# Turning the normalised tokens by transposing DMA transfers instead of TensorE transposes

## The diff under test

The transposes and the copies are taken out. SyncE issues eight transposing DMA transfers a step, one for each tile and half, 128 x 384 fp16 each, from `zh` and `zl` straight to `nT`; each pair waits for the tile's low half. They stand ahead of the load of the tokens of step s+3 in SyncE's order. On TensorE the logits of step s+1 (`log_of`) move from ahead of the key projections to directly behind the gather (`picked`); VectorE's `logits` and `sigmoid` and ScalarE's `score_exp` move forward with them. The PSUM tile `turn_ps` is halved, since only the scatter matrix is still turned through it.

```diff
@@ -1234,7 +1234,7 @@
         eh, el = a.sb("rows_high", [P, D], F16), a.sb("rows_low", [P, D], F16)
         hb = a.sb("h_out", [P, 2, TILES, D], F32)
 
-        A = a.ps("turn_ps", [P, 2, TOK], F16)
+        A = a.ps("turn_ps", [P, TOK], F16)
         ring = [a.ps(f"proj_ps{n}", [P, TOK]) for n in range(2)]
         XY = a.ps("chain_ps", [P, 2, TOK])
         X, Y = XY[:, 0, :], XY[:, 1, :]
@@ -1275,7 +1275,7 @@
         bn_done, stats_done, pool_chain, rstd_done, r2_done = (
             sem(n) for n in ("bn_done", "stats_done", "pool_chain", "rstd_done", "r2_done"))
         h0_done, zh_done, zl_done = sem("h0_done"), sem("zh_done"), sem("zl_done")
-        nT_done, nTe_done = sem("nT_done"), sem("nTe_done")
+        nT_in = sem("nT_in")
         log_done, lgb_done, lgc_done, sexp_done, diag_done, sg_done = (
             sem(n) for n in ("log_done", "lgb_done", "lgc_done", "sexp_done", "diag_done", "sg_done"))
         r_done, cmp_chain, rank_chain, rank_done = (
@@ -1291,6 +1291,7 @@
         e_done, eh_done, el_done = sem("e_done"), sem("eh_done"), sem("el_done")
         t_done, h_done = sem("t_done"), sem("h_done")
         NKV = KC + TILES
+        ZT = 16 * 2 * TILES
         ORDER = (K, V, Q, M, O)
         flags = lambda s: (s >= 1, 0 <= s < STEPS, s + 1 < STEPS, s + 2 < STEPS)
 
@@ -1312,10 +1313,22 @@
                 sp.dma_start(brow[:, n, :], row(t)).then_inc(brow_in, 16)
             sp.dma_start(xin[:, 1], x1_v[1]).then_inc(x_in[1], 16)
 
+            def turn(s):
+
+                reach(sp, t_done, TILES * (s - 2))
+                for t in range(TILES):
+                    c = slice(P * t, P * t + P)
+                    sp.wait_ge(zl_done, TILES * s + t + 1)
+                    for n, of in enumerate((zh, zl)):
+                        sp.dma_start_transpose(out=nT[:, s % NB, :, n, c], in_=of[:, s % NB, t, :]).then_inc(nT_in, 16)
+
+            turn(0)
             for s in range(-1, STEPS + 1):
                 if s >= 1:
                     sp.wait_ge(h_done, TILES * s)
                     sp.dma_start(h_v[s - 1], hb[:, (s - 1) % 2]).then_inc(h_st[(s - 1) % 2], 16)
+                if s + 2 < STEPS:
+                    turn(s + 2)
                 if 2 <= s + 3 < STEPS:
                     sp.wait_ge(h0_done, TILES * (s + 2))
                     sp.dma_start(xin[:, (s + 3) % 2], x1_v[s + 3]).then_inc(x_in[(s + 3) % 2], 16)
@@ -1381,12 +1394,6 @@
                 s_.activation(zh[:, s % NB, t, :], h0[:, s % 4, t, :], ACT.Copy, scale=r2[:, t:t + 1])\
                     .then_inc(zh_done, 1)
 
-            def nT_out(s, k):
-                act.wait_ge(nT_done, KC * s + k + 1)
-                if k == 0:
-                    reach(act, t_done, TILES * (s - 2))
-                s_.copy(nT[:, s % NB, k], A[:]).then_inc(nTe_done, 1)
-
             def score_exp(s):
                 act.wait_ge(lgb_done, s + 1)
                 s_.activation(ex[:], lgb[:], ACT.Exp, scale=-1.0).then_inc(sexp_done, 1)
@@ -1411,7 +1418,7 @@
             def scatter_out(s):
                 act.wait_ge(cT_done, s + 1)
                 reach(act, t_done, TILES * s)
-                s_.copy(cT[0:ROWS, :], A[0:ROWS, 0, :]).then_inc(cTe_done, 1)
+                s_.copy(cT[0:ROWS, :], A[0:ROWS, :]).then_inc(cTe_done, 1)
 
             def q_high(s):
                 act.wait_ge(q_done, s + 1)
@@ -1444,17 +1451,13 @@
             def body(s):
                 tail, main, proj, norm = flags(s)
                 prev, nx, ah = s - 1, s + 1, s + 2
-                if proj:
-                    nT_out(nx, 0)
                 if main:
                     picked_high(s)
                 if proj:
-                    nT_out(nx, 1)
+                    score_exp(nx)
                 if main:
                     q_high(s)
                 if proj:
-                    nT_out(nx, 2)
-                    score_exp(nx)
                     kv_high(nx, 0)
                 if norm:
                     for t in range(TILES):
@@ -1651,11 +1654,15 @@
                 prev, nx, ah = s - 1, s + 1, s + 2
                 if main:
                     picked_low(s)
+                if proj:
+                    logits(nx)
                 if tail:
                     finish(prev, 0)
                     finish(prev, 1)
                 if main:
                     q_low(s)
+                if proj:
+                    sigmoid(nx)
                 if tail:
                     finish(prev, 2)
                 if norm:
@@ -1663,9 +1670,7 @@
                 if tail:
                     finish(prev, 3)
                 if proj:
-                    logits(nx)
                     kv_low(nx, 0)
-                    sigmoid(nx)
                     kv_low(nx, 1)
                 if norm:
                     z_low(ah, 0)
@@ -1812,16 +1817,6 @@
                 mm(out, sl, mh, start=False, stop=False)
                 return mm(out, sh, ml, start=False, stop=last)
 
-            def nT_of(s, k):
-                if k == 0:
-                    pe.wait_ge(zl_done, TILES * (s + 1))
-                    reach(pe, cTe_done, s - 1)
-                reach(pe, nTe_done, KC * s + k)
-                for n, c in enumerate((zh, zl)):
-                    for t in range(TILES):
-                        last = nc.tensor.transpose(A[:, n, P * t:P * t + P], c[:, s % NB, t, P * k:P * k + P], id16[:])
-                last.then_inc(nT_done, 1)
-
             def picked(s):
 
                 pe.wait_ge(rank_done, s + 1)
@@ -1836,14 +1831,14 @@
                 last.then_inc(ns_done, 1)
 
             def turn_scatter(s):
-                reach(pe, nTe_done, KC * min(s + 2, STEPS))
+                reach(pe, cTe_done, s)
                 for t in range(TILES):
-                    last = nc.tensor.transpose(A[0:ROWS, 0, P * t:P * t + P], ch4(t), id16[:])
+                    last = nc.tensor.transpose(A[0:ROWS, P * t:P * t + P], ch4(t), id16[:])
                 last.then_inc(cT_done, 1)
 
             def log_of(s):
 
-                pe.wait_ge(nTe_done, KC * (s + 1))
+                pe.wait_ge(nT_in, ZT * (s + 1))
                 reach(pe, rank_done, s)
                 for t in range(TILES):
                     c = slice(P * t, P * t + P)
@@ -1869,8 +1864,6 @@
                 if n < KC:
                     c = slice(P * n, P * n + P)
                     for k in range(KC):
-                        if n == 0:
-                            pe.wait_ge(nTe_done, KC * s + k + 1)
                         last = three(ps[:], wh[:, K, k, c], wl[:, K, k, c], nT[:, s % NB, k, 0, :],
                                      nT[:, s % NB, k, 1, :], k == 0, k == KC - 1)
                 else:
@@ -1961,26 +1954,20 @@
             def body(s):
                 tail, main, proj, norm = flags(s)
                 prev, nx = s - 1, s + 1
-                if proj:
-                    nT_of(nx, 0)
                 if main:
                     picked(s)
+                if proj:
+                    log_of(nx)
                 if tail:
                     scatter(prev, 0)
-                if proj:
-                    nT_of(nx, 1)
-                if tail:
                     scatter(prev, 1)
                 if main:
                     queries(s)
-                if proj:
-                    nT_of(nx, 2)
                 if tail:
                     for t in (2, 3):
                         mix(prev, t)
                         scatter(prev, t)
                 if proj:
-                    log_of(nx)
                     kv(nx, 0)
                     kv(nx, 1)
                 if main:
```

## What the kernel has to compute

```python
normed = _ln(hidden_states, g1, b1)
scores = jax.nn.sigmoid(jnp.einsum('bld,d->bl', normed, Wr) + br)
_, idx = jax.lax.top_k(-scores, k)                 # k = 10 of 64 nodes
q = (normed @ Wq + bq).reshape(b, l, H, dh)
kk = (normed @ Wk + bk).reshape(b, l, H, dh)
v = (normed @ Wv + bv).reshape(b, l, H, dh)
probs = jax.nn.softmax(jnp.einsum('blhd,bmhd->bhlm', q, kk) / jnp.sqrt(jnp.float32(dh)), axis=-1)
attn_out = jnp.einsum('bhlm,bmhd->blhd', probs, v).reshape(b, l, d) @ Wo + bo
w = scores / (jnp.sum(scores, axis=1, keepdims=True) + 1e-06)
pooled = jnp.einsum('bl,bld->bd', w, normed)
mix_out = (normed + scores[..., None] * pooled[:, None, :]) @ Wm + bm
h = hidden_states + jnp.where(attn_mask[..., None], attn_out, mix_out)
```

## The kernel as it stood

| what | value |
|---|---|
| median of three runs | 1967.73 us (1966.77 to 1968.95) |
| profiled execution, own time / span | 1967.39 us / 1965.6 us |
| TensorE busy, whole span | 1807.3 us (92%) |
| VectorE / ScalarE / GpSimd busy | 62% / 39% / 21% |
| 700 to 1000 us (middle phase): TensorE / VectorE / ScalarE busy | 280.34 / 204.60 / 149.61 us |
| granted TensorE clock, 700 to 1000 us | 1.00 |
| DMA engines' busy share, 700 to 1000 us | 0.14 |
| TensorE transposes of the middle phase, first to last | 592.5 to 1094.7 us |
| third finish of two steps in a row starts at | 758.79 and 792.55 us |
| load of one step's tokens (`mix_x_in`, 768 KB), issue to landing | 6.2 us |

### Its profile

How to read it: one execution, slowest core, us unless ns; L and a number is a source line. 1 busy time by engine, 2 the same in 40 slices (tenths; PEclk the granted TensorE clock), 3 DMA queues, 4 the chain that set the end, 5 groups by cost and what they waited for, 6 DMA issues and landing times. The chain is left out here.

```text
span 1965.6 us, 51154 instructions
## 1 busy us (share of the span) xinstructions
PE 1807.3 (92%) x22162; PEld 1100.0 (56%) x22162; DVE 1220.6 (62%) x2535; ACT 772.5 (39%) x1242; POOL 409.5 (21%) x473
## 2 busy tenths in 40 slices
PE   5999999999847999999999938999999999999999
PEld 2666666666524666656666624555555555555554
DVE  5777777777657666676766537555555555555554
ACT  3454555545325454554545314222222222222221
POOL 3566656566421010101001000000000000000000
PEclk9999999999858999999999978999999999999999
DMA  3112121121040121211111050111111111111100
GB/s 105 56 46 73 46 73 59 59 68 34 35 139 17 34 66 34 64 36 43 56 34 50 18 168 33 39 59 53 56 57 56 50 48 48 48 48 48 49 17 33
DMA packets 88954, 105.77 MB, mean 54 GB/s; under 512 B 25651, under 2 KB 88246, under 8 KB 88758
## 3 DMA queue, kind: packets, MB, share of 16 engines
q1 hardware_dynamic: 88758, 102.87, 16.2%
HBM read 65.11 MB, written 37.75 MB: 52 GB/s over the span
## 5 line engine op out<-in xcount | busy, mean ns | idle before, releaser
L885 ACT ACTIVATE mlp_act<-mlp_u_ps,mlp_u_bias,mlp_u_scale 128x512 f32<-128x512 f32 x192 | 149.3, 777 | 519.0 <-PE mlp_u_ps L1074 519.0
L963 DVE TENSOR_SCALAR mlp_act_high<-mlp_act,mlp_act_scale 128x512 f16<-128x512 f32 x192 | 93.3, 486 | 357.5 <-ACT mlp_act L885 271.2
L1091 PE MATMUL mlp_y_ps<-mlp_w_high,mlp_act_high 128*128 128x384 f16 x768 | 250.4, 326 | 1.3 <-DVE mlp_w_low L955 1.3
L1093 PE MATMUL mlp_y_ps<-mlp_w_high,mlp_act_low 128*128 128x384 f16 x768 | 250.4, 326 | 0.0
L1092 PE MATMUL mlp_y_ps<-mlp_w_low,mlp_act_high 128*128 128x384 f16 x768 | 250.4, 326 | 0.0
L1073 PE MATMUL mlp_u_ps<-mlp_zT_low,mlp_w_high 128*128 128x512 f16 x576 | 219.3, 381 | 0.0
L1072 PE MATMUL mlp_u_ps<-mlp_zT_high,mlp_w_high 128*128 128x512 f16 x576 | 219.3, 381 | 0.0
L1074 PE MATMUL mlp_u_ps<-mlp_zT_high,mlp_w_low 128*128 128x512 f16 x576 | 219.1, 380 | 0.0
L965 DVE SCALAR_TENSOR_TENSOR mlp_act_low<-mlp_act,mlp_act_scale,mlp_act_high 128x512 f16<-128x512 f32 x192 | 144.3, 751 | 6.9
L840 POOL TENSOR_SCALAR mlp_minus_mean<-mlp_mean_var 128x4 f32<-128x4 f32 x16 | 3.7, 234 | 660.8 <-DVE mlp_mean_var L928 660.8
L278 POOL TENSOR_TENSOR gnn_scores<-gnn_scores,gnn_row_max 128x768 f32<-128x768 f32 x64 | 94.3, 1474 | 167.7 <-DVE gnn_row_max L477 167.7
(11 more groups left out here) (347 smaller groups left out, 4860.1 us busy)
## 6 DMA issues: line engine op xcount, KB each, us to landing
gnn_x_in<-in_x_dram SPq DMA_DIRECT2D x16, 768.0 KB, 4.6
x_dram<-gnn_x_out SPq DMA_DIRECT2D x16, 768.0 KB, 4.8
mix_x_in<-x_dram SPq DMA_DIRECT2D x16, 768.0 KB, 6.2
h_dram<-mix_h_out SPq DMA_DIRECT2D x16, 768.0 KB, 4.3
mlp_h_in<-h_dram SPq DMA_DIRECT2D x16, 768.0 KB, 4.5
mlp_x_in<-x_dram SPq DMA_DIRECT2D x16, 768.0 KB, 7.0
out_dram<-mlp_out SPq DMA_DIRECT2D x16, 768.0 KB, 8.2
mlp_w_staging<-in_L_ffn_W_dram SPq DMA_DIRECT2D x6, 768.0 KB, 8.6
```

Of the source, the lines that this page charges most:

```text
L885: s_.activation(act32[:, c % 2, :], u_ps[c % BANKS][:], ACT.Gelu, bias=ubias[:, c:c + 1], scale=us[:, 0:1]).then_inc(gelu_done, 1)
L1091: mm(y, ah[:, c % RING, tk], w2h[:, c, :], start=c == 0, stop=False)
L1093: last = mm(y, al[:, c % RING, tk], w2h[:, c, :], start=False, stop=c == FC - 1)
```

## Timing with the edit

The edit hardly moved the run time (+0.27%).

The changed kernel takes 1971.33 us, median of ten runs (1969.0 to 1974.16), against 1966.8 us for the one before, also of ten (1963.11 to 1968.95): a ratio of 1.0027, 95% interval 1.0017 to 1.0037. It is slower, by about 4.5 us. The profiled execution took 1972.55 us with a span of 1970.8 us.

What follows compares the result with a forecast made beforehand. A chain from the third finish through statistics, powers and first norm to the second key chunk, with VectorE ruling behind the queries, was taken as the bound: 0 ahead, plus 0.2 to 0.3 us over 15 steps, 1972 us (1948 to 2140).

Steps and rivals of the forecast that it cites:

- TensorE's saved work becomes waiting: Middle phase, behind the queries: the third transpose group and the logits taken out lengthen the third-projection wait, 1.2 to 2.3 us a step.
- The moved logits cancel what is saved ahead of the queries: TensorE ahead of the end of the queries: two transpose groups go, 0.90 us, the logits come, 0.91 us; sum 0.
- The sigmoid ahead of the third finish costs: VectorE behind the queries: two sigmoid operations, about 0.4 us, less 0.2 slack, add about 0.2 to 0.3 us a step.
- The transfers overlap: Eight transposing DMA transfers a step, unpriced: taken to overlap; served one after the other they would need 50 us a step.
- The long tail of the range: Upper range to 2140 us, in case the transposing transfers do not overlap and stretch the phase by hundreds of microseconds.
- Where the wait lies: TensorE waits ahead of the third key projection, for the low half of the second key chunk: 10.8 us in nine steps.
- some 4 us from 15 equal steps: Middle phase: about 0.2 to 0.3 us more a step over 15 steps, some 4 us in all, giving 1972 us.
- The strongest way to the other side: If VectorE keeps up behind the queries, 1.35 us comes off each of 15 steps, about 1947 us; faster given 0.24.

## Looking back

### Why the prediction was right

The forecast was 1972 us and slower, since the work taken off TensorE would turn into waiting and the moved operations would cost a little; 1971.33 us was measured. That held for the direction and the mechanism; that the number is so close is in good part luck, as the last point below shows.

The main cause of the outcome: a step in the middle phase goes round a loop, and between the queries and the value projections this loop runs not through TensorE's work but through a chain of small operations that starts when VectorE has read out the query halves (third finish, statistics, GpSimd's powers, first norm, second and third key chunk). With nothing but the statistics moved ahead to the end of the query halves, the changed kernel fell to 32.88 us a step and 1955.84 us, and the kernel before to 33.06 us and 1956.09 us, with all its transposes in place. The change took 1.28 us of work a step off TensorE, but put the logits and the sigmoid onto the loop, and the step went from 33.76 to 33.83 us. With the old order of logits, exponential and sigmoid put back and the transfers kept, a step was 33.11 us and the kernel 1957.64 us: the new order, not the transfers, made the changed kernel slower.

Point by point:

- *TensorE's saved work becomes waiting.* Right. The prediction had the wait grow from 1.2 to about 2.3 us a step; it grew to 2.5 us.
- *The moved logits cancel what is saved ahead of the queries.* Right to within 0.2 us. Two groups of transposes (0.90 us) went and 0.91 us of logits came. From the start of the readout of the gathered low half to the start of the query halves VectorE now takes 2.59 us, 2.20 before; from there to the third finish 2.10, 1.86 before; from the finish to the next readout 29.14, 29.70 before. The first two gaps cost 0.39 and 0.24 us, the last gives back 0.56: the first group, 0.45 us, and about 0.1 us more. The sum is 0.07 us a step, where 0.2 to 0.3 was forecast. Both terms were about twice too large and so still cancelled: with the transposes gone and the old order kept the step fell by 0.65 us, of which one group is 0.45 and the earlier finish about 0.2, and TensorE waits 0.36 us a step for the gathered low half, where the second group had stood; and the moved logits, by the runs with and without them moved, cost 0.38 us (33.11 against 33.49).
- *The sigmoid ahead of the third finish costs.* Right: the third finish comes 0.24 us later behind the start of the query halves than before, where 0.4 less 0.2 of slack was forecast. With the sigmoid alone put back, an undisturbed step is 33.49 us, 0.34 shorter than in the changed kernel. With the whole old order put back and the transfers kept, the kernel took 1957.64 us. So the transfers alone are a gain of about 9 us; the new order gives it away and some more.
- *The transfers overlap.* Right for the steady part: 10.4 us of issue a step, and the last one lands some 6 us before its use. The long tail of the range was not needed.
- *Where the wait lies.* Wrong. The prediction put it ahead of the third key projection, for the low half of the second key chunk. The trace has it ahead of the second value projection, for the low half of the third key chunk (772.96 us before, 778.29 after). The group of waits names the line and the tile, not the chunk; the matmul's form (128 x 384) tells them apart. The chain is the forecast one and goes on to the third key chunk, so the sum did not change.
- *The term that was mis-sized: some 4 us from 15 equal steps.* The steady part gives only about 1 us (13 steps of 0.07). The rest is two things that the prediction did not have. First, the first full step is 2.68 us longer in the profiled runs: the logits wait 1.88 us for transfers that SyncE issues one behind another, and hold the queries up. The old order does not cure it by itself: with it, the statistics wait 2.29 us for a load of tokens that SyncE issues behind the transfers, and the step is 35.21 us. With the old order in that one step and the load ahead of the transfers, it fell from 35.94 to 33.71 us. Second, behind the longer wait TensorE's granted clock sometimes falls: in four of the 13 middle steps of the profiled run the mean granted clock was 0.95 and the step 0.27 to 0.85 us longer, 2.20 us in all. The last step gives back 0.99 us. So the forecast mechanism made about 1 us of the 4.7, and that the sum came out close to the forecast is luck.

The strongest way to the other side, VectorE keeping up and 1947 us, did not come. With the old order put back and the transfers kept, the kernel reached 1957.64 us; the chain still starts with the query halves there, and TensorE still waits 1.4 us a step at its end.

What stays open: which of the steps lose the clock. A wait of the same 2.24 us was followed by a fallen clock in 4 of the 13 middle steps of the changed kernel and in 11 of 13 with the sigmoid put back. The Trainium skill, in "TensorE: Matmul & The Clock Gate", Part 1, says that the gate passes half of the pulses or all, by how busy the engine has been of late. The traces agree as far as they go: the granted clock fell from 1.00 to 0.50, that is from 2.4 to 1.2 GHz, behind stretches in which TensorE was 0.26 and 0.51 us busy of 2.5 us. Nor was the whole-time worth of the first step resolved (1970.17 us with it altered, against 1971.33).

### What to carry to other kernels

In a software pipeline on in-order engines, work taken off the busiest engine pays only as far as it lies on the path that sets a step, and that path may run through the other engines; look for the wait that it already has in every step, follow it back, and ask on which side of the chain's start the removed work lies. Moving an operation forward to fill a gap puts it ahead of everything behind it on three engines: here the logits and the sigmoid, moved ahead of the chain's operations, cost 0.38 and 0.34 us a step and undid a gain of 0.65. And when waits grow, look at the first step of the pipeline and at the granted clock step by step, since a common step that is nearly unchanged can hide both.

### What was not expected of the hardware

A transposing transfer of 128 x 384 fp16 within the core's own memory keeps SyncE's queue busy for 1.19 to 1.32 us in a steady step, a plain load of eight times the bytes for 0.58 us. Eight in a row hold back whatever SyncE issues next by 10.4 us, and move 786 KB in that time, about 76 GB/s. The Trainium skill, in "DMA: Bandwidth & Descriptors", section "Latency and other measured facts", gives 261 GB/s as the effective rate of DMA transposes with a non-contiguous middle dimension. The rate here is lower, with SyncE's queue busy issuing throughout, and the measurement decides.

Behind a wait of 2.24 us in a step of 33.5 us the granted clock fell to half in 11 of 13 steps of one kernel, at 0.67 to 0.89 us each. In the kernels whose longest waits were 0.8 to 1.8 us it was 1.00 in every middle step. The gain of 0.34 us a step from a shorter chain was lost to it almost whole: 1970.76 us against 1971.33.
